# Q and K projections of a two-layer ViT tower in three blocks of 128 features instead of four of 96

**Profile.** One profiled execution on the slowest core, in us unless ns is written; L12 is line 12 of the kernel. 1 busy time (PEld: TensorE's weight loads), 2 busy tenths in 40 slices (PEclk: granted clock), 3 DMA queues, 4 the chain that ended last, 5 costly groups with the idle time before them and its releaser, 6 DMA issues.

```text
span 6445.3 us, 137330 instructions
## 1 busy us (share of the span) xinstructions
PE 5750.3 (89%) x48384; PEld 4425.1 (69%) x48384; DVE 3766.1 (58%) x7488; ACT 2299.5 (36%) x4416; POOL 1518.0 (24%) x1943
## 2 busy tenths in 40 slices
PE   4899998999999999999999999999999999999997
PEld 3666676776776677677766766767766777677665
DVE  1455665556556556556655665565565565566564
ACT  1233333333433333333333333333333333333332
POOL 2222222222222222222222222222222222222221
PEclk7899999999999999999999999999999999999998
DMA  3324334344244244243343342442442432433421
GB/s 59 64 55 79 57 62 74 58 65 70 57 71 68 55 75 65 54 79 62 57 76 57 65 73 56 69 69 56 72 68 54 76 65 54 79 61 58 78 53 30
DMA packets 569074, 411.64 MB, mean 64 GB/s; under 512 B 75642, under 2 KB 568354, under 8 KB 569036
## 3 DMA queue, kind: packets, MB, share of 16 engines
q1 hardware_dynamic: 559052, 407.50, 36.8%
q10 hardware_dynamic: 9984, 3.63, 0.4%
HBM read 154.30 MB, written 19.37 MB: 27 GB/s over the span
## 4 chain that ended last, share of the span: by engine, by line
PE 57%; DVE 20%; issue 13%; DMA 5%; ACT 2%; SPq 1%; POOL 1%; DVEq 0%; POOLq 0%; ACTq 0%
PE ps L431 11%; DVE mx L1085 9%; PE ps L640 8%; PE ps L612 8%; PE ps L480 6%; DMA Qs<-mT 5%; PE ps L651 4%; PE ps L572 3%; DVE inv L1105 3%; PE ps L540 2%; PE ps L541 2%; PE ps L498 2%; DVE n L1046 2%; PE ps L617 2%; DVE st L1028 1%
## 5 line engine op out<-in xcount | busy, mean ns | idle before, releaser
L1085 DVE TENSOR_REDUCE mx<-ps 98x4 f32<-98x788 f32 (+2 forms) x1536 | 1296.9, 866 | 559.5 <-PE ps L576 443.1
L1105 DVE RECIPROCAL inv<-ps 128x396 f32<-128x396 f32 x384 | 1008.6, 2627 | 531.0 <-PE ps L651 530.8
L889 ACT ACTIVATE P<-ps 99x788 f32<-99x788 f32 (+2 forms) x1536 | 1063.5, 741 | 612.0 <-PE ps L617 501.3
L612 PE MATMUL ps<-Qs,Ks 99*99 99x197 bf16 (+2 forms) x6144 | 821.3, 259 | 239.9 <-DVE mx L1085 125.8
L572 PE MATMUL ps<-Ks,Qs 96*98 96x197 bf16 (+2 forms) x6144 | 837.4, 247 | 202.9 <-DVE mx L1085 164.9
L612 PEld LDWEIGHTS ps<-Qs,Ks 99*99 99x99 bf16 (+1 forms) x6144 | 700.0, 137 | 405.6 <-issue 162.3
L572 PEld LDWEIGHTS ps<-Ks,Qs 96*99 96x99 bf16 (+1 forms) x6144 | 651.2, 129 | 369.8 <-DVE mx L1085 256.4
L431 PE MATMUL ps<-w_s,xb 96*98 96x192 f32 (+1 forms) x4096 | 766.1, 341 | 57.5 <-DMA xb<-in_x 57.5
L431 PEld LDWEIGHTS ps<-w_s,xb 96*98 96x98 f32 (+1 forms) x4096 | 724.2, 256 | 91.5 <-issue 57.5
L363 POOL TENSOR_TENSOR O<-O,inv 128x396 f32<-128x396 f32 x384 | 392.4, 1022 | 1659.1 <-DVE inv L1105 1659.1
L1078 DVE TENSOR_TENSOR rest<-ps,parts 96x396 f32<-96x396 f32 x512 | 288.7, 564 | 767.4 <-ACT parts L852 767.4
(11 more groups left out here) (98 smaller groups left out, 7340.1 us busy)
## 6 DMA issues: line engine op xcount, KB each, us to landing
Qs<-parts SPq DMA_DIRECT2D x1536, 74.2 KB, 2.7
Ks<-parts SPq DMA_DIRECT2D x1536, 74.2 KB, 2.7
xb<-in_x SPq DMA_DIRECT2D x384, 196.0 KB, 9.0
xb<-in_x SPq DMA_DIRECT2D x384, 189.0 KB, 10.2
out<-outb SPq DMA_DIRECT2D x256, 73.5 KB
Qs<-mT ACTq DMA_DIRECT2D x256, 13.9 KB
out<-outb SPq DMA_DIRECT2D x128, 0.8 KB
w_s<-in_w SPq DMA_DIRECT2D x1, 582.0 KB
```

What stands on the lines that cost most here:

```text
L612: mm = pe.matmul(ps[0:r, 2 * z + h // 2, c0 + lo:c0 + TOK], Ks[s][0:SR + PARTS, hd, tile_cols(2 * b + a)], Qs[s][0:SR + PARTS, hd, image_c ...
L889: nc.scalar.activation(dst, score_slot(u % 2, ROWS[a], lo, TOK - lo), ACT.Exp, scale=SCALE).then_inc(exp_done[s].sem, 1)
L1085: dve.tensor_reduce(mx[0:ROWS[a], b, a, GH * g:GH * (g + 1)].rearrange("p (k h) -> p k h", k=2), score_slot(u % 2, ROWS[a], 0, keys), AX_X ...
L1105: dve.reciprocal(inv[s][g][:, :], ps[:, 4, 0:PT]).then_inc(inverted[s].sem, 1)
```

**Old kernel.**

- time, median of 3 runs (lowest to highest): 6456.24 us (6452.88 to 6470.19)
- the profiled execution: 6447.06 us, span 6445.3 us, mean granted TensorE clock 0.938
- busy, share of the span: TensorE 89%, its weight loads 69%, VectorE 58%, ScalarE 36%, GpSimd 24%
- chain that ended last: TensorE 57%, VectorE 20%, issue 13%, DMA 5%
- L480 (first layer Q/K): 1024 records, 549 ns each, 433.1 us
- L651 (sums, 128 x 128 on 396 columns): 512 ns each
- L1078 (remainder, 96 x 396): 512 x 564 ns
- L852 (high part, 96 x 396): 512 x 496 ns

**Computes.**

```python
h = _L0_tok_ref(x, W1, b1, ln_w, ln_b, W2, b2)          # patches, layer norm, gelu, second matmul
h = jnp.concatenate([cls_tok, h], axis=1)
h = h + _L0_attn_ref(_layernorm(h), wq, wk, wv, wo)      # causal, q, k, v = x @ w.T
h = h + _L0_ffn_ref(_layernorm(h), ...)
# _L0_ffn_ref: qkv = xf @ Wqkv.T + bqkv + delta, delta from the top 2 of 8 experts of rank 16
# attention: softmax(q k^T * scale) v, then the output projection
```

**Patch.** Q and K together have 384 features. They are now computed as three blocks of 128 features, and parts, remainders and counters go by three. The weight columns are put in another order: block 0 has Q of heads 0 to 7, block 1 has Q of heads 8 to 11 in its first 64 rows and K of heads 8 to 11 in its last 64, block 2 has K of heads 0 to 7. The stacks themselves hold what they held. The fourth block's steps go out of each engine's order; waits that were for the fourth remainder are now for the third.

```diff
+QK = 2 * D // 3
+QK_BLOCKS = 3
...
-        parts = [sb(f"parts{s}", [FC, 4, PARTS, PT], BF16) for s in range(2)]
-        rest = sb("rest", [FC, 4, PT])
+        parts = [sb(f"parts{s}", [QK, QK_BLOCKS, PARTS, PT], BF16) for s in range(2)]
+        rest = sb("rest", [QK, QK_BLOCKS, PT])
...
-            def stack(s, n, qk):
+            def stack(s, n):
-                dst, slots = ((Qs[s], Q_SLOTS), (Ks[s], K_SLOTS))[qk]
                 done = (hi_done[s], mid_done[s], lo_done[s])
+                q8 = (0, Qs[s], Q_SLOTS, slice(0, 128), slice(0, 8))
+                q4 = (0, Qs[s], Q_SLOTS, slice(0, 64), slice(8, HEADS))
+                k4 = (1, Ks[s], K_SLOTS, slice(64, 128), slice(8, HEADS))
+                k8 = (1, Ks[s], K_SLOTS, slice(0, 128), slice(0, 8))
...
-                for m in (2 * qk, 2 * qk + 1):
-                    heads = slice(6 * (m % 2), 6 * (m % 2) + 6)
+                for m, held in enumerate(([q8], [q4, k4], [k8])):
                     for r in range(PARTS):
                         sp.wait_ge(done[r].sem, done[r].at(n, m + 1))
-                        for slot in slots[r]:
-                            sp.dma_start(dst[HD * slot:HD * (slot + 1), heads, :],
-                                         parts[s][:, m, r, :]).then_inc(stack_in[qk][s].sem, 16)
+                        for qk, dst, slots, rows, heads in held:
+                            for slot in slots[r]:
+                                sp.dma_start(dst[HD * slot:HD * (slot + 1), heads, :],
+                                             parts[s][rows, m, r, :]).then_inc(stack_in[qk][s].sem, 16)
...
# GpSimd
-                    cut_chunks(0, emb, range(3))
+                    cut_chunks(0, emb, range(2))
                 divide(1, i, 0)
                 if emb is not None:
-                    cut_chunks(0, emb, [3])
+                    cut_chunks(0, emb, [2])
...
# TensorE, qk1 (qk2_start and qk2 likewise)
-                    mm = pe.matmul(ps[0:FC, 6 + m % 2, 0:PT], wqkv_s[0][:, c, m * FC:(m + 1) * FC], nT1[:, c, :],
+                    mm = pe.matmul(ps[0:QK, 6 + m % 2, 0:PT], wqkv_s[0][:, c, m * QK:(m + 1) * QK], nT1[:, c, :],
...
             def v1(n, b):
-                pe.wait_ge(rest_done[0].sem, rest_done[0].at(n, b + 3))
+                pe.wait_ge(rest_done[0].sem, rest_done[0].at(n, QK_BLOCKS))
...
                 a0(turn_max, 1, e0)
-                qk2_start(i, 3, (rest_done[1], i, 2))
-                qk2(i, 3)
                 a0(av, 1)
                 d1(patch, 0, 0, (rest_done[1], i, 3))
...
-                d1(patch, 1, 0, (rest_done[1], i, 4))
+                d1(patch, 1, 0, (rest_done[1], i, 3))
...
                 av(1, i, 3)
-                d1(qk1, 3)
                 pass2(1, i, 5)
                 sums(1, i, 1)
...
# ScalarE and VectorE: high and remainder of m = 3 go, in both sets
-                high(1, i, 3)
-                d1(high, 0, emb, 3)
-                remainder(1, i, 3, r1)
-                d1(remainder, 0, emb, 3, (1, i))
...
# host: order of the weight columns
-    order = np.array([(6 * m + h) * HD + j for m in range(2) for j in range(HD) for h in range(6)])
+    eight = np.array([h * HD + j for j in range(HD) for h in range(8)])
+    four = np.array([h * HD + j for j in range(HD) for h in range(8, HEADS)])
     def qkv_cols(wt):
-        return np.concatenate([wt[:, 0:D][:, order], wt[:, D:2 * D][:, order], wt[:, 2 * D:]], axis=1)
+        return np.concatenate([wt[:, eight], wt[:, four], wt[:, D + four], wt[:, D + eight], wt[:, 2 * D:]], axis=1)
```

More of the change, by code:

```diff
@@ L174, in vit_tower @@
         n1T_copied = cnt("n1T_copied", 2)
[L175 to L179, removed]
+        qk_mm = cnt2("qk_mm", QK_BLOCKS)
+        hi_done = cnt2("hi_done", QK_BLOCKS)
+        rest_done = cnt2("rest_done", QK_BLOCKS)
+        lo_done = cnt2("lo_done", QK_BLOCKS)
+        mid_done = cnt2("mid_done", QK_BLOCKS)
         stack_in = [cnt2(f"{qk}stack_in", 2 * SLOTS * 16) for qk in "qk"]
@@ L275, in body @@
                     store(done)
-                stack(1, i, 0)
-                stack(1, i, 1)
+                stack(1, i)
                 if emb is not None:
-                    stack(0, emb, 0)
-                    stack(0, emb, 1)
+                    stack(0, emb)
                 if load is not None:
@@ L291, in _ @@
                 sp.wait_ge(patch_mm.sem, patch_mm.at(n, 2))
-                stack(0, n, 0)
-                stack(0, n, 1)
+                stack(0, n)
                 load_x(n + 1)
@@ L375, in body @@
                     keep(0, att)
-                cut_chunks(1, i, range(4))
+                cut_chunks(1, i, range(QK_BLOCKS))
                 if att is not None:
@@ L401, in embed @@
                         rsqrt(which, n, b, used)
-                cut_chunks(0, n, range(4))
+                cut_chunks(0, n, range(QK_BLOCKS))
             embed(0)
@@ L530, in qk2_start @@
                 pe.wait_ge(reader[0].sem, reader[0].at(reader[1], reader[2]))
-                pe.matmul(ps[0:FC, 6 + m % 2, 0:PT], wqkv_s[1][0:FC, 0, m * FC:(m + 1) * FC], nT2[0:FC, 0, 0:PT],
+                pe.matmul(ps[0:QK, 6 + m % 2, 0:PT], wqkv_s[1][0:FC, 0, m * QK:(m + 1) * QK], nT2[0:FC, 0, 0:PT],
                           start=True, stop=False)
@@ L537, in qk2 @@
                     pe.wait_ge(hwT_copied.sem, hwT_copied.at(n, 2))
-                dst = ps[0:FC, 6 + m % 2, 0:PT]
-                cols = slice(m * FC, (m + 1) * FC)
+                dst = ps[0:QK, 6 + m % 2, 0:PT]
+                cols = slice(m * QK, (m + 1) * QK)
                 pe.matmul(dst, wqkv_s[1][:, 1, cols], nT2[:, 1, 0:PT], start=False, stop=False)
@@ L663, in embed @@
                     turn_n1(n, b)
-                for m in range(4):
+                for m in range(QK_BLOCKS):
                     qk1(n, m)
@@ L769, in body @@
                 pass1(1, i, 5, e1)
-                v2(i, 1, (h0_normed, emb, 2) if emb is not None else (rest_done[1], i, 4))
+                v2(i, 1, (h0_normed, emb, 2) if emb is not None else (rest_done[1], i, 3))
                 pass1(1, i, 6, e1)
@@ L851, in high @@
                 act.wait_ge(qk_mm[s].sem, qk_mm[s].at(n, m + 1))
-                nc.scalar.activation(parts[s][:, m, 0, :], ps[0:FC, 6 + m % 2, 0:PT], ACT.Copy).then_inc(hi_done[s].sem, 1)
+                nc.scalar.activation(parts[s][:, m, 0, :], ps[0:QK, 6 + m % 2, 0:PT], ACT.Copy).then_inc(hi_done[s].sem, 1)
             def copy_v(s, n, b):
@@ L1077, in remainder @@
                     dve.wait_ge(lo_done[before[0]].sem, lo_done[before[0]].at(before[1], m + 1))
-                dve.tensor_tensor(rest[:, m, :], ps[0:FC, 6 + m % 2, 0:PT], parts[s][:, m, 0, :],
+                dve.tensor_tensor(rest[:, m, :], ps[0:QK, 6 + m % 2, 0:PT], parts[s][:, m, 0, :],
                                   ALU.subtract).then_inc(rest_done[s].sem, 1)
```

**After the run.** Slower: a run takes 0.92% more time than it did.

The changed kernel took 6520.23 us (median of 4 runs, 6518.31 to 6523.48) beside 6461.18 us for the kernel before (median of 4 runs, 6452.88 to 6470.19; one run more than in the table of the profile before): a ratio of 1.0092, 95% interval 1.0079 to 1.0105. It is slower, by 59 us, though TensorE issues fewer matmuls.

What follows compares the result with a forecast made beforehand. The prediction took TensorE to bound the kernel (busy 89% of the span); 2.1 + 0.5 + 1.0 = 3.6 us per pair, times 62, is 223 us off 6456, giving 6233; it predicted 6235 us, range 6150 to 6330.

Steps and rivals of the forecast that it cites:

- the last block's cut on GpSimd now ends some 3 us earlier, so the load starts and ends earlier: Image load behind the last stack: an earlier cut was to start it earlier, gaining 1.0 us per pair.
- bytes and count stay the same: Transfers to the stacks: their bytes and DMA count were taken to stay the same after the change.
- The second layer's fourth block: Behind the turning of the maxima, TensorE alone on the chain: removing the block was to save 2.1 us per pair.
- The first layer's fourth block: It holds TensorE 1.5 us, but the next sum needs a reciprocal, so only about 0.5 us per pair was counted.
- The three that stay cost what they did.: Remaining Q/K projection blocks: cost unchanged, since engines take time by the 396 columns, not by the partitions.
- The way to the other side: TensorE clock: denser stream granted 0.88 instead of 0.938, adding 363 us, ending near 6590 us; slower given chance 0.03.
- The pair's length and count: Steady loop: one pair of images takes about 99.7 us, and savings per pair were multiplied by 62.
- The transfers: TensorE's 2.22 us idle for Qs<-mT while the DMA engines are full: 1.0 us per pair counted as saved.

**Why the prediction was wrong.**

It said 6235 us (6150 to 6330), faster; the kernel took 6520.23 us, 59 us more than before.

**The main cause.** SyncE copies the parts of Q and K into the stacks, in the first layer right ahead of the load of the next images. The change turned these stack transfers of 74.2 KB into some of 99.0 KB and some of 49.5 KB, with six of 99.0 KB right ahead of the image load. The last packet of that load ends 22.67 us after its issue instead of 20.71, and TensorE, which needs a small transfer issued behind it (Qs<-mT, 13.9 KB), begins pass 2 of the attention 1.91 us later in each loop body. Behind that longer wait it runs at half clock for 3.41 us per body instead of 1.20, which takes about half of what the missing fourth block of the second layer gives. With the same three blocks, but the 49.5 KB transfers last in the first layer, the kernel took 6399.24 us, 0.8% less than the kernel before. Part of the later end is leftover: 99.0 KB per issue of 0.64 us is about 155 GB/s (74.2 KB: 116), the full queues of the changed kernel moved 112 to 116 GB/s, and the last stack packet ends 1.72 us after the load's issue instead of 0.78. The other microsecond is slower packets of the load itself, 142 ns each on average instead of 129 (57 bodies); why they are slower is not explained.

**The step that failed: "the last block's cut on GpSimd now ends some 3 us earlier, so the load starts and ends earlier", counted as a gain of 1.0 us per pair.** It is a loss of 1.91. The last cut doesn't end 3 us earlier: on GpSimd it stands behind a division by the reciprocal, as in the kernel before, and that reciprocal ends no sooner. Over 57 bodies it ends 3.88 us ahead of the load's issue in the kernel before and 3.79 us in the changed one. In one body, the division and the cut:

```profile
3237.46 1.02 POOL L363 TENSOR_TENSOR O<-O,inv 128x396 f32<-128x396 f32 x1 [1.03 <-DVE inv L1105]
3238.57 0.51 POOL L343 CAST parts<-rest 96x396 bf16<-96x396 f32 x1
3239.16 0.94 POOL L345 TENSOR_TENSOR parts<-rest,parts 96x396 bf16<-96x396 f32 x1
```

and in the changed kernel:

```profile
3267.57 1.02 POOL L366 TENSOR_TENSOR O<-O,inv 128x396 f32<-128x396 f32 x1 [4.04 <-DVE inv L1103]
3268.54 0.51 POOL L346 CAST parts<-rest 128x396 bf16<-128x396 f32 x1
3269.12 0.93 POOL L348 TENSOR_TENSOR parts<-rest,parts 128x396 bf16<-128x396 f32 x1
```

Nor does the load wait for that cut. SyncE issues 24 stack transfers in a nearly unbroken row, about 0.64 us each, from the first block's parts on: 15.8 us from the first stack transfer to the load in the kernel before (3228.20 to 3243.96), 15.6 after (3258.24 to 3273.85). There are still 24. Next to nothing was there to be won, and the sum "bytes and count stay the same" missed that their order in time did not: 99.0 KB per 0.64 us and then the load.

**The second layer's fourth block, counted as 2.1 us.** The mechanism held, the size was off. With the image load halved in both kernels the stretch of the body that held it falls from 13.36 to 11.86 us, 1.50 us. Most of the rest, 0.54 us, is a new wait: the fourth block had covered the time in which ScalarE copies the turned maxima out of PSUM bank 5, which the next matmuls overwrite. In the changed kernel only 0.71 us of the 1.50 came through; the other 0.8 was lost to the half clock behind the longer wait. With matmuls of no use put in that wait the stretch took 11.48 us and the kernel 6477.13 us.

**The first layer's fourth block, counted as 0.5 us.** From the first layer's first block to the sum behind the place of the fourth, TensorE takes 11.89 us instead of 12.16 (57 bodies): 0.27 us. That the reciprocal stands in the way was right. It begins 1.22 us behind the sum before it in both kernels; the next sum, which found it done before, now waits 0.64 us for it, and the two sums start 3.99 us apart instead of 4.34. The three wider blocks ahead of them take 0.08 us of that back. It doesn't reach the total in full, as part of it only lengthens the wait for Qs<-mT.

**"The three that stay cost what they did."** Right for the vector engines (564 to 567 ns, 496 to 500 ns). The first layer's projection matmuls show 570 ns instead of 549, but mostly because the same half-clock stretch now falls on fewer of them (114 of 768 records, 125 of 1024 before); outside the half clock they take 520 ns instead of 513. With that much width, but TensorE's idle gap filled and half of the image load left out, the three-block kernel took 6178.53 us against 6284.45 for four blocks with half the load, so width is not the cause.

**The way to the other side** was put down to a denser stream being granted a lower clock, ending near 6590 us. The mean clock did fall, 0.938 to 0.922, but less, and not from a denser stream: TensorE was busy 87% of the span instead of 89%, and filling the waits ahead of the half-clock stretches with matmuls took those stretches away. The 3% given to slower was too little. The pair's length and count (99.7 us, 62) were near enough: bodies take 97.91 us and number 64. The transfers were the one term taken from a queue that is full (a DMA share of 1.04) and that both outcomes hung on, and it was counted as a gain with no row that showed what the load waits for.

**What to carry to other kernels.**

When blocks are merged, look at what the new transfer sizes do to whatever is issued behind them: equal bytes and an equal number of transfers in another order moved this kernel from 0.9% slower to 0.8% faster. Before counting on an earlier start of a transfer, find what its queue does in the time before: here an unbroken row of 24 issues set the start, and not the data. Look, too, where in its engine's fixed order the step stands that is to end earlier, and what that order makes it wait for. And before taking out work that stands in front of a wait, ask whether it covered that wait, and whether TensorE keeps its clock without it.

**What the runs showed of the hardware.**

- **A small transfer on a queue of its own still came behind the load.** Qs<-mT is issued on ScalarE's queue while SyncE's queue still moves the image load. In one body of the kernel before it was issued at 3259.79; its 39 packets all started between 3264.77 and 3265.52, and the load's last packet ended at 3265.10. In the changed kernel: issued 3289.59, packets 3296.01 to 3296.91, load's end 3296.45. Over 57 bodies its first packet started 3.45 us after its issue in the kernel before and 5.28 us in the changed one, in each body within 1.8 us of the load's end. With one image of each pair left out of the load the same transfer was issued 5 to 6 us after the end of the load (15.72 against 10.72 us in the kernel before, 18.45 against 12.25 in the changed one, means from the load's issue), its first packet started 1.4 us after its issue, and it didn't hold TensorE up in the steady loop. The Trainium skill, page "DMA: Bandwidth & Descriptors", section "Queues, rings and completion order", says that each DMA engine takes turns between the queues that have work, packet by packet. By that the small transfer would have come in among the load's packets soon after its issue; here it came in at their end, and the measurement decides. Why is open; what the page calls a packet is a group of descriptors, and no run shows whether the profile's packets are the same.
- **The same idle gap is or isn't followed by half clock.** TensorE's 1.32 us gap at the start of a body was followed by 6.8 us at 1.2 GHz in each of 58 bodies of the changed kernel with half the load, in none of 58 of the kernel before with half the load, in about half of the bodies of the changed kernel (3.53 us per body in all) and a third of those of the kernel before (2.35). What TensorE did ahead of it was the same (busy 3.29 of 5 us); what differed was the length of the body (97.29 and 95.57 us in the half-load pair). The Trainium skill, page "TensorE: Matmul & The Clock Gate", section "What's actually happening", says that the chip's look at activity runs on by itself and not from the kernel's start, so that the same work can meet it in another phase; the traces agree with that, but no run here set the phase on purpose. Filling the gap with 1.29 us of matmuls took 184 us off the changed kernel with half the load (6362.99 to 6178.53; ratios to the kernel before 0.984 and 0.9584).
